# Reordering the scatters and loads between the two halves of a fused cross-attention and expert-FFN kernel

## The diff under test

The scatter of batch 0 stands at step 26 in place of 28, without the zero columns (pads), which go to step 19. SyncE loads the second raw weight block before the sorted rows of batch 0, and the sorted rows of batch 1 before the ninth block; the x1 part of the rows (the columns for the residual) is loaded after one more block. The ring of raw weights has three buffers, the third in a part of `aug` that the last heads leave free. The four x1 and xT jobs of batch 0 stand at other steps, its sT jobs at step 34, and the sT jobs of batch 1 after stage 6 in place of 5. In the tail both pairs of a batch are scaled before the first scatter, and in batch 1 both pairs' statistics come before the rows.

```diff
-    X1_AT = 2
-    HALF0_REST = [[], [("logits", 0)], [], [("rank", 0)]] + [[]] * 10 + [[("sT", 0), ("sT", 1)], [("sT", 2), ("sT", 3)]]
+    HALF0 = (([("x1", t) for t in range(QT)], ((21, 0), (22, 0), (22, 1), (23, 0))),
+             ([("xT", t) for t in range(QT)], ((23, 1), (24, 0), (24, 1), (25, 0))),
+             ([("logits", 0), ("rank", 0)], ((25, 1), (26, 1))),
+             ([("sT", t) for t in range(QT)], ((34, 1),) * QT))
-    SCATTER_AT = 28
+    PADS_AT, SCATTER_AT = 19, 26
-    RAW, RW = 2, 3
-    SORT1_AT = 5
+    RAW, RW = 3, 3
+    SORT1_AT = 6
...
+        w1f = [over(f"w1f{i}", [P, NW, KC, P], fp32, "ctxT_s", i * WB) for i in range(2)] + [
+            over("w1f2", [P, NW, KC, P], fp32, "aug", 2 * (2 * GH * SQ * 2) - WB)]
...
-        at = 2 * (GB * GH + NORM_AT + BACK) + X1_AT
-        for i, jobs in enumerate([[("x1", t)] for t in range(QT)] + [[("xT", t)] for t in range(QT)] + HALF0_REST):
-            STEP_MISC[(at + i) // 2, (at + i) % 2] += jobs
+        for jobs, places in HALF0:
+            for job, place in zip(jobs, places):
+                STEP_MISC[place].append(job)
...
                 sp.dma_start(srt[b][:, :, 0:D], rows_of[:, :, 0:D]).then_inc(ld_sort[b], 16)
+
+            def load_sorted_x1(b):
+                rows_of = by_expert[b].rearrange("(s p) r -> p s r", p=P)
                 sp.dma_start(srt[b][:, :, D:ROW], rows_of[:, :, D:ROW]).then_inc(ld_sort_x1[b], 16)
...
             load_w1(0, experts_of)
+            load_w1(1, experts_of)
             load_sorted(0)
-            for i in range(1, IC):
+            load_w1(2, experts_of)
+            load_sorted_x1(0)
+            for i in range(3, IC):
                 load_w1(i, experts_of)
             experts_of = window_experts(1)
+            load_sorted(1)
             load_w1(IC, experts_of)
-            load_sorted(1)
+            load_sorted_x1(1)
...
                 if n == SCATTER_AT:
+                    scatter_rows(0)
+                if n == PADS_AT:
+                    for slot_sem in aug_done:
+                        pool.wait_ge(slot_sem, 16 * (len(RUNS_Q) + len(RUNS_K)) * NG // SLOTS)
+                    pool.wait_ge(mid_done, 2 * NU)
                     for b in range(B):
                         for part in range(2):
                             nc.gpsimd.memset(xsT[b][part][:, :, SQ:SP_COLS].bitcast(fp32), 0.0).then_inc(pads_done, 1)
-                    scatter_rows(0)
...
-            for t in range(0, NT, 2):
-                row_scale(2, t, FFN_EPS, 2)
-                scatter_out(t)
-                scatter_out(t + 1)
+            for b in range(B):
+                for t in range(b * QT, (b + 1) * QT, 2):
+                    row_scale(2, t, FFN_EPS, 2)
+                for t in range(b * QT, (b + 1) * QT):
+                    scatter_out(t)
...
-            last_stage(QT)
-            last_stage(QT + 2)
+            last_stats(QT)
+            last_stats(QT + 2)
+            last_rows(QT)
+            last_rows(QT + 2)
```

More of the change, by code:

```diff
@@ L102, in cross_attention_moe_ffn @@
         wqkv = sb("wqkv", [P, 3, KC, D])
-        w1f = [over(f"w1f{i}", [P, NW, KC, P], fp32, "ctxT_s", i * WB) for i in range(RAW)]
         wo_att = sb("wo_att", [P, GB // 2, D])
@@ L127, in cross_attention_moe_ffn @@
         wr_s = sb("wr_s", [P, KC, E])
-        gam, bet, bo_s = (over(n, [P, D], fp32, "ctxT_s", RAW * WB + 4 * i * D) for i, n in enumerate(
+        gam, bet, bo_s = (over(n, [P, D], fp32, "ctxT_s", 2 * WB + 4 * i * D) for i, n in enumerate(
             ("gam", "bet", "bo_s")))
-        b1p = over("b1p", [P, NW, IC, E], fp32, "ctxT_s", RAW * WB + 4 * 3 * D)
+        b1p = over("b1p", [P, NW, IC, E], fp32, "ctxT_s", 2 * WB + 4 * 3 * D)
         mask = sb("mask", [P, SQ], bf16)
@@ L956, in _, with last_stats @@
                     addends(1)
-            def last_stage(t):
+            def last_stats(t):
                 nonlocal own
@@ L974, in last_stage, with last_rows @@
                     nc.vector.bn_aggr(mv[:, 2, i, :], stats[:, 2, i, :]).then_inc(stat_done, 1)
+            def last_rows(t):
+                nonlocal own
+                b = t // QT
+                two = (t, t + 1)
                 dve.wait_ge(stat_done, 2 * NT + t + 2)
@@ L986, in last_stage @@
                                                    op0=ALU.mult, op1=ALU.add).then_inc(z_done, 1)
-            last_stage(0)
+            last_stats(0)
+            last_rows(0)
             cut_g(IC + 1)
             cut_low(IC + 3)
-            last_stage(2)
+            last_stats(2)
+            last_rows(2)
             for i in range(IC + 2, NU2):
```

## What the kernel has to compute

```python
x = x + xattn(layernorm(x), ctx, ctx, Wq, Wk, Wv, Wo)      # 16 heads, causal, (2, 512, 256)
h = layernorm(x).reshape(-1, 256)
expert = argmax(h @ W_router)                              # one of 4 for each row
mid = gelu(h @ W1[expert] + b1[expert])                    # 1024 wide, exact gelu
y = layer_norm(mid @ Wo + bo + h) * gamma + beta
x = x + y
```

## Where the time went without the edit

| what | before |
|---|---|
| time, median of 3 | 264.26 us (264.25 to 265.05) |
| the profiled execution | 265.56 us, span 263.6 us |
| TensorE busy, share of span | 209.6 us, 80% |
| VectorE / ScalarE / GpSimd busy | 64% / 48% / 24% |
| mean granted TensorE clock | 0.907 |
| 129.6 to 138.9 us: TensorE busy, granted clock | 0.02 us, 0.65 |
| 146.2 to 186.3 us: TensorE busy, granted clock | 38.78 us, 0.92 |
| 186.3 to 192.6 us: TensorE busy, granted clock | 0.12 us, 0.83 |
| 206.0 to 249.0 us: TensorE busy, granted clock | 41.58 us, 1.00 |
| first load of sorted rows (batch 0) issued | 134.56 us |
| last TensorE work | 249.75 us |

### Profiler output for the unedited kernel

How to read it: one execution, slowest core, us unless ns; L and a number is a source line. 1 busy time by engine, 2 the same in 40 slices (tenths; PEclk the granted TensorE clock), 3 DMA queues, 4 the chain that set the end, 5 groups by cost and what they waited for, 6 DMA issues and landing times.

```text
span 263.6 us, 4770 instructions
## 1 busy us (share of the span) xinstructions
PE 209.6 (80%) x1535; PEld 151.1 (57%) x1535; DVE 167.9 (64%) x501; ACT 126.9 (48%) x220; POOL 62.6 (24%) x108
## 2 busy tenths in 40 slices
PE   0869998994999997999607898999279799999900
PEld 0424375441445444564304898999269799999800
DVE  3572898987289997856124379696326578835371
ACT  1244533761464652456514474566337577675300
POOL 3671640003000003811800030070000016500063
PEclk9997999998699999997956798899959999999965
DMA  6827687479422400000649303347660534450011
GB/s 157 285 82 197 181 229 187 102 207 200 86 58 67 122 1 2 2 1 3 219 134 265 102 1 101 102 165 197 175 183 6 156 95 133 138 158 0 0 40 40
DMA packets 39327, 30.18 MB, mean 115 GB/s; under 512 B 2984, under 2 KB 37928, under 8 KB 39304
## 3 DMA queue, kind: packets, MB, share of 16 engines
q1 hardware_dynamic: 38104, 26.34, 36.8%
q0 software_dynamic: 1200, 3.55, 3.9%
HBM read 23.49 MB, written 6.30 MB: 113 GB/s over the span
## 4 chain that ended last, share of the span: by engine, by line
PE 46%; DVE 13%; DMA 11%; issue 10%; POOL 8%; SPq 6%; ACT 5%; ACTq 0%; DVEq 0%; POOLq 0%
PE ps L1193 18%; PE ps L1218 7%; DVE ps L735 5%; PE ps L1035 4%; PE ps L1049 4%; DMA w1f<-in_w 3%; PE ps L1088 3%; DMA aug<-mrow 3%; SPq L387 2%; PE ps L1066 2%; PE ps L1117 2%; PE ps L1023 2%; DMA sorted<-by_expert 2%; POOL rstd L451 2%; DVE w1l L884 2%
## 5 line engine op out<-in xcount | busy, mean ns | idle before, releaser
L1193 PE MATMUL ps<-xsT,w1h 128*128 x320 | 64.3, 295 | 4.0 <-DVE w1l L884 2.2
L735 DVE CUSTOM_DVE_ANT_0 ps<-ps,mask 128x512 f32<-128x512 f32 (+3 forms) x128 | 58.5, 523 | 9.8 <-PE ps L1049 9.6
L1193 PEld LDWEIGHTS ps<-xsT,w1h 128*128 128x128 f32 x320 | 53.7, 201 | 4.8 <-issue 4.1
L658 ACT ACTIVATE g_ring<-ps,b1w 128x256 f32 x80 | 38.0, 475 | 29.9 <-PE ps L1193 28.3
L1193 PE MATMUL ps<-xsT,w1l 128*128 x160 | 46.7, 292 | 0.0
L633 ACT ACTIVATE pT<-ps 128x512 f32<-128x512 f32 x32 | 19.1, 597 | 37.0 <-PE ps L1072 37.0
L1066 PE MATMUL ps<-aug 98*128 98x512 bf16 (+3 forms) x128 | 30.3, 314 | 4.1 <-DMA aug<-mrow 3.6
L1193 PEld LDWEIGHTS ps<-xsT,w1l 128*128 128x128 f32 x160 | 32.1, 201 | 0.0
L1049 PE MATMUL ps<-aug 96*128 96x512 bf16 (+3 forms) x128 | 28.3, 308 | 3.4 <-DVE mmax L735 2.9
L884 DVE TENSOR_TENSOR w1l<-w1f,w1h 128x1280 fp32r<-128x1280 f32 x16 | 24.2, 1513 | 6.7 <-ACT w1h L604 6.7
L447 POOL TENSOR_SCALAR veps<-mv 128x1 f32<-128x1 f32 (+1 forms) x18 | 5.0, 279 | 97.1 <-DVE mv L974 62.6
(11 more groups left out here) (117 smaller groups left out, 325.9 us busy)
## 6 DMA issues: line engine op xcount, KB each, us to landing
w1f<-in_w SPq DMA_DIRECT2D x80, 128.0 KB, 2.5
parts_scratch<-split SPq DMA_DIRECT2D x24, 128.0 KB
aug<-parts_scratch SPq DMA_DIRECT2D x16, 192.0 KB, 3.3
aug<-parts_scratch SPq DMA_DIRECT2D x16, 128.0 KB, 3.4
sorted<-by_expert SPq DMA_DIRECT2D x2, 514.0 KB, 5.8
rows_s<-in_x SPq DMA_DIRECT2D x2, 512.0 KB, 6.0
ctxT_s<-in_ctxT SPq DMA_DIRECT2D x2, 512.0 KB, 8.5
aug<-parts_scratch SPq DMA_DIRECT2D x16, 64.0 KB, 3.5
```

Source lines behind the costliest of these rows:

```text
L658: nc.scalar.activation(g_ring[:, i % 2, bass.ds(starts[j], W)], ps[:, h_bank(i, j), 0:W], ACT.Gelu, bias=b1w[:, i // IC, j, i % IC:i % IC ...
L735: last = nc.vector.tensor_tensor_reduce(out=scores, in0=scores, in1=mask[:, SQ - S_LEN[qt]:SQ], scale=1.0, scalar=NEG, op0=ALU.add, op1=AL ...
L1193: last = nc.tensor.matmul(bank, w[:, j, k, :], xsT[b][part][:, k, bass.ds(starts[j], W)], start=(k == 0 and w is high and part == 0), stop ...
```

## Forecast, written ahead of the run

The prediction took TensorE to bound the kernel, standing still twice for sorted rows. Its sum was 264.3 - 5.5 (first stall) - 7.2 (second stall) - 0.9 (tail) = 250.7 us; forecast 251.0 us, range 247.0 to 256.5.

## Timing with the edit

New time over old: 0.9537, so faster.

The changed kernel takes 251.92 us (251.38 to 252.63, four executions) against 264.25 us: a ratio of 0.9537, 95% interval 0.9493 to 0.9582. In a second measurement it took 251.37 us (six executions) against 263.31 us, a ratio of 0.9576 (0.9526 to 0.9626).

A forecast was written before the change was run, and what follows sets the result against it.

The forecast's parts named there:

- The second stall: TensorE's wait for batch 1's sorted rows: all 6.2 us claimed to go, 7.2 us with the low clock after it.
- 1 us of low clock: In the stage after batch 1's wait for sorted rows, 4.66 us against 3.57 to 3.60 later: about 1 us claimed saved.
- The first stall: TensorE's 9.30 us wait for batch 0's sorted rows: earlier scatter and reload, plus moved transposes, claimed to save 5.5 us.
- 2 us of weighing: Batch 0's transposes moved behind two weighing steps, claimed to fill another 2 us of TensorE's wait for sorted rows.
- The tail: Kernel's end: interleaving hides the second pair's scaling, first scatter leaves about 1 us later; 0.9 us claimed saved in all.
- The moved x1 products: Batch 0's x1 jobs at other steps: claimed to count as nothing, since VectorE is full there.
- The way to slower that was named: Batch 1's high parts on ScalarE behind the ninth weight block's cut; late loads keep both stalls, about 266 us; slower 0.03.

## Afterwards

### Why the prediction was right

- **The total.** The forecast was 251.0 us with a range of 247.0 to 256.5; measured were 251.92 us, and 251.37 us in a second measurement. The direction, the mechanism and most of the sizes held. The main cause of the gain is that TensorE no longer stands still for rows that come back sorted by expert: 9.30 and 6.18 us of such waits before, 0.18 us and none after. Shorter waits of 4.56 and 1.51 us for other things stand in their place. Two edits to the old kernel alone, the early scatter of batch 0 and batch 1's reload ahead of the ninth weight block, brought the end of the trace 11.22 us nearer, of 13.27 us for the whole change (12.73 us in a second trace), counted from a mark that all kernels share. Timed, the two edits give a ratio of 0.9717 (255.06 us), the whole change 0.9537 and 0.9576: about 61 to 67% of the gain.

- **The second stall, forecast at 7.2 us with the clock, was worth 7.75 us** (8.0 in the second trace): from the first expert stage of batch 0 to that of batch 1, 61.20 us became 53.45 us. The reason given held. SyncE issues in program order, and the sorted rows stood behind a weight block that waited for a free buffer. Swapping the two lines in the old kernel took 6.58 us off its trace; with the early scatter in place it took 4.7 us off the time (259.78 to 255.06 us).

  That the sum came out so close is in part luck. The forecast was 6.2 us of waiting and 1 us of low clock. In this stretch TensorE's idle time fell by only 5.3 us (9.06 to 3.79), since 1.51 us of new waiting came in, while its busy time fell by 2.5 us (52.14 to 49.66), at a mean granted clock of 0.94 in place of 0.89.

  What the forecast did not see is that this cure is given more than once. With the rows put back behind the block, but three buffers and the later transposes kept, no wait returned, and the time was 250.20 us beside 251.37 us for the changed kernel. There the rows landed at 184.14 us and TensorE came to them at 185.89; without the later step, which puts 4.8 us of stages ahead of them, it would have come at an estimated 181.1 us and waited some 3 us. By the same estimate the later step alone, in the old kernel, would have left about 1.2 us of the 6.18: the rows landed at 192.46 us, and TensorE would have come to them 4.8 us after 186.4. Neither the buffer nor the later step was run alone. The swap alone does not do it all either: it left a wait of 1.64 us, because SyncE was still held by the eighth weight block and by reads of expert numbers into registers until 183.9 us, 2.2 us after the scatter had landed.

  The Trainium skill ("DMA: Bandwidth & Descriptors", section "Anatomy of one DMA — SWDGE (gpsimd) path") says, of DMAs that GpSimd issues, that any wait on a semaphore is served on the issuing sequencer before dispatch, not by the DMA engines. The traces agree for SyncE: in the old kernel the ninth block's loads left from 184.59 us, right after the cut that they waited for had ended at 184.42, and the reload behind them at 187.24 us, though its scatter had landed at 181.20 us.

- **The first stall, forecast at 5.5 us, gave 4.6 us** (4.0 in the second trace), the term of the sum that was too large. The forecast had the reload leave 4 us earlier, and put 2 us of weighing ahead of the transposes to fill the wait. Both came about: the reload left 4.4 us earlier, counted from the mark (3.5 in the second trace), and the stretch from the transposes to the first expert stage went from 7.3 to 5.6 us (5.3). What the forecast left out is that the reload itself became slower. Behind two weight blocks in the queue it took 5.74 us to land, against 4.22 us behind one; all four traces with the new order have 5.5 to 6.0 us, all four with the old one 4.2 to 4.3. So the rows came only 2.9 us earlier (2.1). That the second block is the reason was not tested apart. A second wait comes due at the same moment: TensorE stands 4.56 us for the last head's exponentials, which ScalarE does behind the cut of the first weight block, and that block's load left ScalarE idle for 2.83 us. In the first trace the rows came last, by 0.18 us; in the second the exponentials did. The early scatter alone, in the old kernel, brought the first expert stage 3.4 us earlier and the end 4.4 us.

- **The tail, forecast at 0.9 us, was worth 1.03 us** (14.45 us from the first pair's sums to the end became 13.42 us). The second pair's scaling is hidden as forecast, and the first scatter leaves 0.7 us later after the sums, where about 1 us was forecast.

- **The moved x1 products, forecast at nothing, are not settled.** With them put back the end came 0.6 to 1.2 us later in the trace, but two traces of one and the same changed kernel differ by 0.5 us there and by 0.9 us in the time of the slots. The time of 254.16 us is 2.2 to 2.8 us above the changed kernel's, but its interval overlaps with the changed kernel's, and the second of these was taken on another chip.

- **What the third buffer, the later transposes of both batches and the rest of the load order add beyond this is open.** By the traces it is little: of the 13.27 us, the two edits are 11.22, the tail 1.03 and the x1 products 0 to 1.2 us. By the spans of all executions, 253.15 us in the median with the two edits and 249.45 us for the changed kernel, 3.7 us are left, of which the tail is 1.0; how the rest falls on these parts, the x1 products and the chips was not taken apart.

- **The way to slower that was named did begin to show.** Batch 1's high parts now stand on ScalarE behind the cut of the ninth weight block (184.13 to 185.39 us), and TensorE waits 1.51 us until 187.30 us. The weight block itself was in time, so it stayed at that.

### What to carry to other kernels

Before giving an engine more work or buffers, look at which DMA stands ahead of the late one in its issuing queue, and at what that one waits for: a load that is ready can sit behind one that isn't, and swapping two lines was worth 4.7 us of 260 in the time, 6.6 to 6.8 us in the traces. Price a filled wait by every input of the work that is to fill it: here the filler waited for another engine that stood behind another load. When a load moves up, check whether it still takes as long beside its new neighbours: here 5.74 us in place of 4.22. And where two edits cure the same wait, taking out one alone says nothing about its worth; try each without the other.

### What the runs showed that was not expected

- The same program's executions and traces differ more than some parts of the change are worth: two traces of the changed kernel have the slots of batch 0 at 24.22 and 25.10 us from the shared mark, with the granted clock low in different stages.
- Equal totals can hide low clock in different places. The first expert stage lasted 5.2 us in one trace of the changed kernel, at a granted clock of 0.67, and 6.4 us in the other, at 0.52 (140.68 to 145.86, 141.61 to 148.01), beside 3.57 us for a stage at full clock. But the third stage took 4.75 us in the one and 3.58 us in the other, so that from the first stage to batch 1's first the two took 53.45 and 53.21 us.
- Reading five numbers into registers holds SyncE's queue for 2.7 us (181.16 to 183.87 in the old kernel with the two lines swapped), and the reload that was ready stood behind it.
- Between the last matmul of attention and the first expert stage TensorE waits 2.66 us for nothing that the profile shows, and 1.41 us ahead of batch 1's. The code there reads five window positions into registers; that this is the reason was not tested.
